# Routing of 11 of 13 groups placed inside the attention steps of a fused early-fusion block

### What does this kernel compute?

```python
def reference(x, txt, ...):               # x: 64 images 3x224x224, txt: 64 x 77 x 192
    h = tok(x)                            # 196 tokens of 192 for each image
    h = concatenate([h, txt], axis=1)     # 64 x 273 x 192
    h = h + attn(layernorm(h))            # 12 heads of 16, a token doesn't attend to itself
    return h + ffn(layernorm(h))

def attn(x):
    q, k, v = split(x @ w_qkv + b_qkv)
    a = q @ k.T * scale
    a = where(mask, -inf, a)              # the diagonal, but for token 0
    return softmax(a) @ v @ w_proj + b_proj

def ffn(x):                               # 8 experts, hidden 256, the best 2 of each token
    logits = gelu(x @ w1 + b1) @ w2 + b2              # routing: 192 -> 96 -> 8
    routing = softmax(logits)
    topv, topi = top_k(routing, 2)
    sparse = scatter(topv, topi) / (sum + 1e-8)
    z = gelu(einsum('bsh,ehd->bsed', x, down_w) + down_b)
    moe = einsum('bseh,bse->bsh', z @ up_w, sparse)
    return layernorm_affine(x + moe, gamma, beta)
```

### What was edited?

The routing of groups 0 to 10 is cut into 33 pieces of 448 tokens (3 to a group) and placed in the attention steps: a piece is loaded from mixed_scratch when its images are stored, normalised one step later, turned (T0, T1) two steps later; once in a group (a window) its three hidden products (H0 to H2), their Gelus and 12 logit products (L) follow, then 38 small VectorE operations over two steps with the prefix products (P), and 24 scatters over four steps, six to a step. The products use the four work banks; banks and sequence numbers now come from a table over all steps (PLACE), and the programs of SyncE, GpSimd, ScalarE and VectorE are written out for all 68 steps in place of loops. In attend the first routing product is a float32 product of two parts (192 inputs as 2 x 96), no high and low parts. The stores of the attention use the buffer of the residual (h_out is gone). route keeps groups 11 and 12, and does the 16 splits of the experts' weights after them. Semaphores of a few buffers are indexed by two in place of four or three.

```diff
+FUSED_GROUPS = 11
...
-    ORDER = [u for pair in zip(BEFORE, AFTER) for units in pair for u in units]
-    assert sorted(ORDER) == sorted(FRONT + MAXIMA + CORE + FINISH)
+    ROUTING = [[], ["P", "T0", "T1"], [], [], [], [], [], [], [], ["H0", "H1", "H2"], ["L"], []]
+    assert sorted(sum(BEFORE + AFTER, [])) == sorted(FRONT + MAXIMA + CORE + FINISH)
+
+    LOAD_STEP = [(PIECE * (n + 1) - 1) // NT + 5 for n in range(PIECES)]
+    LOAD = {at: n for n, at in enumerate(LOAD_STEP)}
+    STATS = {at + 1: n for n, at in enumerate(LOAD_STEP)}
+    TURN = {at + 2: n for n, at in enumerate(LOAD_STEP)}
+    WINDOW_STEP = LOAD_STEP[G - 1::G]
+    WINDOW = {at + 2: g for g, at in enumerate(WINDOW_STEP)}
+    CHOICE = {at + 3: g for g, at in enumerate(WINDOW_STEP)}
+    PREFIX = {at + 4: g for g, at in enumerate(WINDOW_STEP)}
+    HALF = C // 2
+    SCATTER = {at + 5 + 2 * j + i: (g, j, HALF * i) for g, at in enumerate(WINDOW_STEP) for j in range(TOP_K)
+               for i in range(2)}
+    SECOND = {at + 7: g for g, at in enumerate(WINDOW_STEP)}
+    assert max(SCATTER) < NI + R and len(SCATTER) == 2 * TOP_K * FUSED_GROUPS and len(LOAD) == PIECES
...
+    PLACE = {}
+    for s in range(NI + R):
+        for h in range(H):
+            for name in BEFORE[h] + AFTER[h] + ROUTING[h]:
+                if Step(s).has(name):
+                    PLACE[name, s] = len(PLACE)
 
     def half(image):
 
         n, k, r = image
         return r % 2, R // 2 * k + r // 2
 
-    def steps(engine, do):
-        for s in range(2 * R):
-            do(Step(s // R, s % R))
-        with nc.Fori(2, NI // R - 1, engines=[engine.engine], hint_back_edge=True) as k:
-            for r in range(R):
-                do(Step(k, r))
-        for s in range(NI - R, NI + R):
-            do(Step(s // R, s % R))
+    def steps(do):
+        for s in range(NI + R):
+            do(Step(s))
...
+                if st_.s in LOAD:
+                    n = LOAD[st_.s]
+                    i, last = n % XR, st_.s - 5
+                    for image in (last - 1, last):
+                        sp.wait_ge(stored[image % 2], 32 * (image // 2 + 1))
+                    if n >= XR:
+                        gone = n - XR
+                        for j in range(TOP_K):
+                            sp.wait_ge(scattered[j][gone % G], 16 * TT * (gone // G + 1))
+                    else:
+                        sp.wait_ge(gate_zeros, GATE_ZEROS)
+                    dma(xn[i][:, :, 0:E], src[PIECE * n:PIECE * (n + 1)].rearrange("(p t) e -> p t e", t=TT), piece_in[n % G])
...
+            def deviation(n):
+                pool.wait_ge(r_stats, 2 * TT * (n + 1))
+                nc.gpsimd.tensor_scalar(r_veps[:], r_mv[:, :, 1], LN_EPS, None, ALU.add).then_inc(r_pool, 1)
+                pool.wait_ge(r_pool, 2 * n + 1)
+                nc.gpsimd.tensor_tensor(kept["scale"][:, TT * n:TT * (n + 1)], r_veps[:], minus_half[0:TR, 0:1].to_broadcast(
+                    [TR, TT]), ALU.pow).then_inc(r_pool, 1)
+
+            def scatter(s, first, count):
+
+                if s not in SCATTER:
+                    return
+                g, j, at = SCATTER[s]
+                for c in range(at + first, at + first + count):
+                    n, t = G * g + c // TT, c % TT
+                    if j == 0:
+                        pool.wait_ge(gate_step, GATE_OPS * (g + 1))
+                    else:
+                        pool.wait_ge(second_ready, 2 * (n + 1))
+                    if t == 0:
+                        wait(pool, scattered[j][n % G], 16 * TT * g)
+                    nc.gpsimd.indirect_dma_start(
+                        out=kept["sorted"][:, :],
+                        out_offset=bass.IndirectOffsetOnAxis(ap=slot[j][g % 2][:, c:c + 1], axis=0),
+                        in_=xn[n % XR][:, t, :], in_offset=None).then_inc(scattered[j][n % G], 16)
...
+                scatter(st_.s, 0, 2)
                 if st_.core is not None:
                     mask_self(0, st_.core)
                 if st_.maxima is not None:
                     widen(1, st_.maxima)
+                if st_.s in STATS:
+                    deviation(STATS[st_.s])
...
+                scatter(st_.s, 2, 2)
                 if st_.core is not None:
                     mask_self(1, st_.core)
+                scatter(st_.s, 4, 1)
...
+                if kind == "T":
+                    n = TURN[st_.s]
+                    pe.wait_ge(xn_ready, TT * (n + 1))
+                    for t in range(TT):
+                        last = pe.transpose(wb[0:96, t * TR:(t + 1) * TR], xn[n % XR][:, t, j * 96:(j + 1) * 96],
+                                            ident[0:TR, 0:TR])
+                elif kind == "H":
+                    n = G * WINDOW[st_.s] + j
+                    turned = Step(LOAD_STEP[n] + 2)
+                    for half_turned in ("T0", "T1"):
+                        pe.wait_ge(work_free[turned.bank(half_turned)], turned.turns(half_turned) + 1)
+                    for f in range(2):
+                        last = pe.matmul(wb[0:RH, 0:PIECE], w1_sb[:, f, :], xT[n % G][:, f, :], start=(f == 0), stop=(f == 1))
+                elif kind == "L":
+                    for i in range(G):
+                        pe.wait_ge(work_free[st_.bank(f"H{i}")], st_.turns(f"H{i}") + 1)
+                    for c in range(C):
+                        last = pe.matmul(wb[0:TR, c * NE:(c + 1) * NE], xT[c // TT][:, 0, c % TT * TR:(c % TT + 1) * TR],
+                                         w2_sb[:], start=True, stop=True)
+                elif kind == "P":
+                    pe.wait_ge(gate_step, GATE_OPS * PREFIX[st_.s] + AT_EXCLUSIVE)
+                    both, before = (v[part][:].rearrange("p e c -> p (e c)") for part in ("both", "exclusive"))
+                    pe.matmul(wb[:, 0:NE * C], sum_before[:], both, start=True, stop=False)
+                    pe.matmul(wb[:, 0:NE * C], sum_all[:], before, start=False, stop=True)
+                    last = pe.matmul(wb[:, NE * C:NE * (C + 1)], sum_all[:], v["inclusive"][:, :, C - 1],
+                                     start=True, stop=True)
...
+                        act.wait_ge(work_ready, Step(WINDOW_STEP[n // G - 1] + 2).seq("L") + 1)
+                    ins = nc.scalar.copy(xT[n % G][:, j, :], wb[0:96, 0:PIECE])
+                elif kind == "H":
+                    ins = nc.scalar.activation(xT[j][:, 0, :], wb[0:RH, 0:PIECE], ACT.Gelu, bias=b1_sb[:, 0:1])
...
+                    if h == 0 and st_.s in CHOICE:
+                        g = CHOICE[st_.s]
+                        act.wait_ge(gate_step, GATE_OPS * g + AT_SHIFTED)
+                        nc.scalar.activation(v["routing"][:], v["routing"][:], ACT.Exp).then_inc(ex_ready, 1)
+                    if h >= H - TT and st_.s in STATS:
+                        n, t = STATS[st_.s], h - (H - TT)
+                        act.wait_ge(shift_ready, n + 1)
+                        at = slice(TT * n + t, TT * n + t + 1)
+                        nc.scalar.activation(xn[n % XR][:, t, 0:E], xn[n % XR][:, t, 0:E], ACT.Identity,
+                                             bias=kept["shift"][:, at], scale=kept["scale"][:, at]).then_inc(xn_ready, 1)
...
+            def piece_statistics(n):
+                i = n % XR
+                dve.wait_ge(piece_in[n % G], 16 * (n // G + 1))
+                for t in range(TT):
+                    nc.vector.bn_stats(r_bst[:, t, :], xn[i][:, t, 0:E]).then_inc(r_stats, 1)
+
+            def piece_moments(n):
+                dve.wait_ge(r_stats, 2 * TT * n + TT)
+                wait(dve, r_pool, 2 * n)
+                for t in range(TT):
+                    nc.vector.bn_aggr(r_mv[:, t, :], r_bst[:, t, :]).then_inc(r_stats, 1)
+
+            def piece_shift(n):
+                dve.wait_ge(r_pool, 2 * (n + 1))
+                dve.wait_ge(r_stats, 2 * TT * (n + 1))
+                columns = slice(TT * n, TT * (n + 1))
+                nc.vector.scalar_tensor_tensor(kept["shift"][:, columns], r_mv[:, :, 0], -1.0, kept["scale"][:, columns],
+                                               ALU.mult, ALU.mult).then_inc(shift_ready, 1)
+
+            def target(n, j):
+
+                return nc.vector.tensor_scalar(xn[n % XR][:, :, E].bitcast(I32), token_of[:],
+                                               float(PIECE * n + TOKENS * j), None, ALU.add)
+
+            def second(n):
+
+                dve.wait_ge(scattered[0][n % G], 16 * TT * (n // G + 1))
+                columns = slice(TT * (n % G), TT * (n % G + 1))
+                nc.vector.tensor_copy(xn[n % XR][:, :, E + 1], gate2[n // G % 2][:, columns]).then_inc(second_ready, 1)
+                target(n, 1).then_inc(second_ready, 1)
...
+            def choose(g):
+
+                at = [0]
+
+                def own():
+                    dve.wait_ge(gate_step, GATE_OPS * g + at[0])
+
+                def done(ins):
+                    at[0] += 1
+                    ins.then_inc(gate_step, 1)
+
```

(142 more changed lines are left out.)

340 lines of the change are left out of this document (207 added, 133 removed).

### What does the profiler show before the change?

The page is one execution under the profiler, slowest core; times in us unless marked ns, Lnnn a source line. Parts: engine busy times, 40 slices in busy tenths (PEclk is TensorE's granted clock), DMA queues, the critical chain, the costliest instruction groups (busy, mean ns, idle before and its releaser), DMA issues. The chain is left out here.

```text
span 3448.7 us, 71226 instructions
## 1 busy us (share of the span) xinstructions
PE 2833.4 (82%) x22549; PEld 1956.8 (57%) x22549; DVE 2228.1 (65%) x4807; ACT 1820.0 (53%) x3711; POOL 1600.5 (46%) x2202
## 2 busy tenths in 40 slices
PE   4998599999999999999999996433431799997899
PEld 3988456566656666566656553332331788886222
DVE  2555566666666666666666663755563788887664
ACT  3664255555555555555555543533431688886654
POOL 0000454555455545555555432366667466665343
PEclk9999699999999999999999997555555899999555
DMA  6663655655566556655565542332324344443984
GB/s 137 171 170 88 79 65 75 75 75 67 72 74 78 68 70 75 78 69 67 76 75 74 68 60 67 99 97 85 97 70 114 116 131 129 132 128 104 267 229 119
DMA packets 316969, 344.04 MB, mean 100 GB/s; under 512 B 46434, under 2 KB 271700, under 8 KB 313124
## 3 DMA queue, kind: packets, MB, share of 16 engines
q1 hardware_dynamic: 286020, 271.79, 44.8%
q0 software_dynamic: 29568, 59.00, 5.2%
q10 hardware_dynamic: 1120, 9.63, 1.0%
HBM read 157.11 MB, written 101.82 MB: 75 GB/s over the span
## 5 line engine op out<-in xcount | busy, mean ns | idle before, releaser
L1008 DVE TENSOR_REDUCE a_mx<-a_sm 128x2 f32<-128x546 f32 x768 | 555.8, 724 | 308.0 <-PE a_sm L786 276.2
L856 ACT ACTIVATE a_p<-a_st 128x546 f32<-128x546 f32 x768 | 478.7, 623 | 299.1 <-PE a_st L783 275.9
L783 PE MATMUL a_sm<-a_kst,a_qst 96*128 96x273 bf16 x1536 | 362.2, 287 | 51.3 <-DVE a_mx L1008 41.3
L1689 POOL DMA_INDIRECT results_scratch<-x_y,x_rows x304 | 294.0, 967 | 215.1 <-ACT x_y L1780 144.3
L1299 POOL DMA_INDIRECT sorted_scratch<-r_x,r_slot_of x312 | 297.1, 952 | 111.8 <-issue 93.0
L644 POOL TENSOR_SCALAR_AFFINE_SELECT a_p<-a_p 128x508 f32<-128x508 f32 (+1 forms) x384 | 242.2, 655 | 220.7 <-ACT a_p L856 220.7
L783 PE MATMUL a_st<-a_qst,a_kst 98*128 98x273 bf16 x1536 | 315.8, 288 | 27.8 <-ACT a_p L856 22.4
L692 POOL TENSOR_TENSOR a_parts<-a_qkr,a_parts 96x1092 bf16<-96x1092 f32 x64 | 144.7, 2261 | 364.5 <-DVE a_parts L984 364.5
L786 PE MATMUL a_sm<-neg_diag,ident_bf 128*128 128x128 bf16 x1536 | 309.2, 222 | 0.0
L783 PEld LDWEIGHTS a_sm<-a_kst,a_qst 96*128 96x128 bf16 x1536 | 150.7, 98 | 191.2 <-DVE a_mx L1008 139.5
L207 PE MATMUL t_prod<-t_w,t_pixT 128*128 128x191 f32 x1176 | 216.5, 334 | 24.8 <-ACT t_pixT L303 12.0
(11 more groups left out here) (234 smaller groups left out, 6871.0 us busy)
## 6 DMA issues: line engine op xcount, KB each, us to landing
a_qst<-a_parts SPq DMA_DIRECT2D x384, 102.4 KB, 4.5
a_kst<-a_parts SPq DMA_DIRECT2D x384, 102.4 KB, 5.4
t_pix<-x SPq DMA_DIRECT2D x42, 896.0 KB, 18.7
x_rows<-sorted_scratch SPq DMA_DIRECT2D x76, 416.0 KB, 3.4
f_r<-results_scratch SPq DMA_DIRECT2D x78, 336.0 KB, 8.7
r_h<-mixed_scratch SPq DMA_DIRECT2D x39, 336.0 KB, 4.5
f_h<-mixed_scratch SPq DMA_DIRECT2D x39, 336.0 KB, 6.0
out<-f_y SPq DMA_DIRECT2D x39, 336.0 KB, 3.7
```

What stands on the lines that cost most here:

```text
L783: last = pe.matmul(bank[:, t, 0:NT], left[0:rows, h, TILES[t]], right[0:rows, h, 0:NT], start=True, stop=not mask)
L856: nc.scalar.activation(prob[h // HG][:, h % HG], st[:, :, 0:NT], ACT.Exp).then_inc(exp_done, 1)
L1008: nc.vector.tensor_reduce(mx[:, :, h], sm[:, :, 0:NT], AX.X, ALU.max).then_inc(max_done, 1)
L1689: nc.gpsimd.indirect_dma_start(out=kept["results"][:, :], out_offset=bass.IndirectOffsetOnAxis(ap=rows[b % XB][:, t, E:E + 1].bitcast(I32) ...
```

### How long did it take before?

| | |
|---|---|
| median of 3 runs | 3449.28 us (3443.22 to 3454.46) |
| the profiled execution | 3450.46 us, span 3448.7 us |
| TensorE busy | 2833.4 us (82%) |
| VectorE busy | 2228.1 us (65%) |
| ScalarE busy | 1820.0 us (53%) |
| GpSimd busy | 1600.5 us (46%) |
| mean granted clock | 0.871 of full speed |

### What did the forecast say?

TensorE was taken to bound the attention, latency and GpSimd's scatters the routing behind it. 3449 less 390 saved plus 140 paid in the attention gave 3199 us; 3210 us was named, range 3150 to 3290.

### Did it help?

Run time went down by 5.4%.

The changed kernel takes 3262.77 us (median of four runs, 3248.66 to 3279.65) against 3451.87 us before (four runs): a ratio of 0.9458, 95% interval 0.942 to 0.9495, or 189 us less. The profiled execution is the longest of the four (span 3277.9 us), 16.9 us above the median, so what its trace shows of the attention's cost is up to some 17 us more than in a median one.

The account below looks back on a forecast made before the run.

Parts of the forecast that it names:

- the main mechanism: 11 groups move from a routing stage bound by latency and scatters into the attention, where TensorE sets the pace; 390 us saved.
- What is left of the stage: Routing stage behind the attention: start, two groups, table of blocks, 16 weight splits and last 12 scatters, together 160 us.
- the routing's products on TensorE: In the attention: transposes 42 us, hidden products 30, logit products 17 and prefix sums 11, together 100 us.
- stalls and the rest: In the attention: table loads beside Gelus, added VectorE operations and scatters cost 1 to 1.5 us in each of 33 pieces, 40 us.
- The price of the products: On TensorE in the attention: 66 products of 448 columns at about 0.45 us, by 183 ns for 192 columns in float32.
- TensorE's time counts in full: In the attention every column of TensorE is paid for; the moved products cost 100 us.
- ScalarE as the place of the stalls: Two table loads of 1.28 us beside three Gelus in each of 11 windows hold the next exponential back; within the 40 us.
- Writing out the loops changes next to nothing: Engine programs written out in place of loops: next to no effect, no term in the sum.

Follow-up runs that it names:

- gate products moved: Changed kernel with VectorE's small choice operations placed so gate products do not run beside GpSimd's 2.25 us subtraction; 3229.64 us, ratio 0.9353.
- three placements: Changed kernel with gate products kept off GpSimd's subtraction, prefix products one head later, a step's last scatter ahead of that subtraction; 3204.17 us, ratio 0.9293.

### Why was the prediction right, and where its sum was not?

The prediction said 3210 us, 3150 to 3290, faster; measured were 3262.77 us. Direction and the main mechanism hold, but two terms of the sum were too small, and two errors the other way hid part of that.

The main cause of the gain: behind the attention stood a routing stage in which the engines waited for each other (GpSimd busy 342.5 us, TensorE 213.6 of 584.9 us), and 11 of its 13 groups left it. From the last row maximum of the attention to the first transpose of the expert stage the kernel took 584.9 us before and 163.5 us after, 421 us less. Both numbers hold 34 us in which the attention still drains. The stage itself went from 551 to 129 us; the prediction said 550 to 160 us, 390 less. What is left of the stage was put 31 us too high.

The attention had to pay for it, since TensorE sets its pace: 250.1 us more between the first and the last row maximum. The prediction put 140 us there, and so missed by 110 us. By parts:

| part | predicted | measured |
|---|---|---|
| the routing's products on TensorE | 100 us | 133.7 us |
| stalls and the rest | 40 us | 116.4 us: 45.0 idle, 71.4 slower products of the attention |

The trace is of the longest of four executions, 17 us above the median, so in a median one the cost is up to 17 us less.

- The price of the products. The prediction took 0.45 us for a float32 product of 448 columns, from 183 ns for a record of 192 columns. But the trace writes a float32 product as two instructions: the 144 records of the attention's projection from which that figure came were 72 products. The hidden products (the first of the routing, 448 columns) took 52.3 us for 66, where 30 us was said; the logit products (8 columns) 28.9 us for 17 us, the prefix products 15.3 us for 11 us. The transposes, one record each, took 38.4 us where 42 us was said. The failed step is the count of records for a product. The Trainium skill, page FP8 and Floating Point Precision, section "TensorE Precision Notes", says that true float32 goes through the array in four passes. The trace agrees: six hidden products take 4.59 us from the start of the first to the start of what follows them, 0.77 us each, which is 4.1 cycles a column at 2.4 GHz.
- That TensorE's time counts in full there was right: with the hidden products made twice, 50 us more of them, the kernel took 3332.8 us, 70 us more, and the attention of the profiled execution was 50 us longer.
- ScalarE as the place of the stalls was wrong. The prediction expected two table loads of 1.28 us and three Gelus in each window (the step in which a group's hidden and logit products run) to hold the next exponential back. TensorE's waits for the exponentials fell from 20.4 to 6.9 us, and with the Gelus of the attention made plain copies, and so without table loads there, the kernel took 3263.5 us, no change.
- The stalls come from VectorE, and more than half of the 116 us from the clock, which the prediction left out. TensorE's waits for the row maxima grew from 41.3 to 105.2 us. The longest, 2.6 us in each group (3.3 us in the first), arise where a tiny gate product of VectorE runs into GpSimd's 2.25 us subtraction and is held for 2.18 us; others, up to 1.9 us, where the last scatter of a step makes GpSimd's masking late, so that VectorE's 0.44 us subtraction of the low parts takes 2.25 us (8 times). At such holes, and at the windows, TensorE's clock was at 1.2 GHz, 249 us in 26 stretches against 17 us before. With the gate products, the prefix products and one scatter of a step placed elsewhere and no work changed, the kernel took 3204.2 us, 59 us less than the changed kernel, about half of the 116 us. In its profiled execution the low stretches are 106 us, TensorE's idle time is 94.5 us and its busy time 60 us less; that execution is the shortest of its four and the changed kernel's the longest, so these three overstate the gain.
- The low stretches at the windows, in 9 of 11 groups, come from the 12 logit products of 8 columns on 112 columns of weights: with one product of 96 columns in their place the stretches were gone in all groups, and the kernel took 3215.6 us, 47 us less for 24 us of products less. Whether the number, the few columns or the loads of weights of these products do it is not shown.
- "Writing out the loops changes next to nothing" was wrong by 26 us. The kernel before with its loops written out and nothing else took 3425.2 us, ratio 0.9928 (0.9911 to 0.9944). So of the 189 us, 26 us belong to the writing out and 163 us to the moved routing, and the attention's real price for the routing is 276 us (1952.7 against 1677.0 us), of which 134 us are its products.
- The prediction was lucky in part. The attention's cost was too low by 136 us against the kernel with written-out loops. The 26 us of the writing out and the 31 us less in what is left of the routing stage, neither foreseen, went the other way; without them the same misses would have given some 3320 us, an estimate that lies outside the range.

The same bookkeeping for every kernel (one profiled execution each; TensorE in the attention, from first to last row maximum, in us; the routing's products with overlaps counted once; "own" is busy time less these; low is time at the lower clock from 432 us on):

| kernel | stretch | idle | routing products | own | low |
|---|---|---|---|---|---|
| before | 1702.6 | 76.8 | 0 | 1625.8 | 17 |
| before, loops written out | 1677.0 | 65.4 | 0 | 1611.6 | 0 |
| changed | 1952.7 | 121.8 | 133.7 | 1697.2 | 249 |
| Gelus made plain copies | 1928.5 | 115.1 | 133.1 | 1680.3 | 208 |
| gate products moved | 1902.8 | 109.1 | 124.6 | 1669.1 | 154 |
| three placements | 1865.0 | 94.5 | 122.6 | 1647.9 | 106 |
| one logit product | 1882.7 | 118.6 | 108.1 | 1656.0 | 147 |
| hidden products twice | 2002.3 | 116.2 | 182.3 | 1703.8 | 259 |

The attention's own products are the same in all eight. Over the 1611.6 us without low clock they take 36, 44, 58, 69, 86 and 92 us more at 106, 147, 154, 208, 249 and 259 us of low clock: 0.30 to 0.37 us for each microsecond. Only the kernel before stands off this line, with 14 us more at 17 us.

What stays open: why a step in a loop takes 0.26 us more in 26.4 than one written out; why the clock stays up at the windows of some groups (2 of 11 in the changed kernel, 4 of 11 with the Gelus made plain copies and the same TensorE program). The changed kernel also makes the first routing product in the attention in float32, in two parts of the input, in place of five float32r products of high and low parts; no run has the placement without that, so how much of the gain it carries is not shown.

### What carries over to other kernels?

Work from a stage bound by latency is well placed in one bound by TensorE, if what it adds to TensorE is counted in full and float32 products are counted as such: two records and 4.1 cycles a column here. Before placing small VectorE and GpSimd operations in a tight pipeline, look in the timeline for what the other engine runs at that moment: a 0.17 us operation at the wrong place was 2.2 us long, and cost TensorE the hole and the clock behind it. The place costs nothing to change: 59 us came back without any work taken out.

### What did the runs show of the hardware that was not expected?

- The clock falls without a hole as well: TensorE was 4.00 of 4 us busy in the three steps of 4 us up to 1132 us, the last with 24 instructions of 8 columns (12 products), and then was at 1.2 GHz for some 10 us; without these products it stayed at 2.4 GHz. The Trainium skill, page TensorE: Matmul & The Clock Gate, section "HAM oscillation — how this bites in real kernels", tells of the clock going down and up again with idle holes between groups of products, there waits of some 3 to 5 us for a DMA. The second stretch of each group agrees in kind, but here a hole of 2.6 us was enough, and six times one of 1.9 us; the first stretch came without any hole.
- The time of one and the same program goes with the clock: the four runs of the changed kernel took 3248.7, 3259.2, 3266.3 and 3279.7 us at mean clocks of 0.894, 0.892, 0.890 and 0.887.
- A VectorE operation with one input was held by GpSimd, too: the cast of the query and key parts (L1170) took 0.90 to 1.16 us in place of 0.73 us in 34 of the 38 cases in which it started beside GpSimd's masking, and in none of the other 24.
